# A four-layer graph network on eight cores: the first transposed adjacency on ScalarE's queue, two small operations on VectorE, and new orders of loads and instructions

### What does this kernel compute?

```python
x = layernorm(x + L0(x, adj)); x = layernorm(x + L1(x, adj))
x = layernorm(x + L2(x, adj)); x = layernorm(x + L3(x, adj, mask=adj))

# L0: degree norm, gate
norm  = (adj.sum(-1) + 1e-6) ** -0.5
f_hom = (adj @ ((x @ theta) * norm)) * norm
gate  = sigmoid(x @ W_t + b_t)
out   = elu(gate * f_hom + (1 - gate) * (x @ W_h))
# L1: GIN
out = relu(((1 + eps) * x + adj @ x) @ W1 + b1) @ W2 + b2
# L2: 1x1 conv, 17-tap conv, nearness messages, GRU
x_conv = relu(bn2(conv17(relu(bn1(conv1(x))))) + x)
A = exp(-dist(s, s)) * adj;  x_nmp = A @ relu(x @ w_msg.T + b_msg)
out = gru([x_conv, x_nmp], x)
# L3: 8-head attention, edge bias adj * W_e, masked by adj
out = softmax(q k / 4 + edge_bias, masked) @ v @ W_o.T
```

### Which lines change?

ScalarE issues the first transposed adjacency on its own queue before all else. SyncE's loads come in another order. The last norm's two epsilons go from GpSimd to VectorE. `near_edges(0)` moves from GpSimd to VectorE (the other three stay). The addition for `one_eps` is taken out of `fold_norms` into `shift_eps` and has its own semaphore, and `fold_norms` comes later. GpSimd makes the first mask at the start. On every engine calls are reordered; the lists are cut here to the front and two later places.

```diff
             # SyncE
+            load_rows()
             load_adj(0)
             load_xT(0)
-            load_rows()
             load_consts(0, D, "w0_hom")
             load_consts(D, START["ident"], "w0_het")
             load_consts(START["ident"], LAYER_START, "front_const")
-            load_adjT(0)
+            load_adj(1)
+            load_x(0)
             load_xT(1)
-            load_adj(1)
+            load_adjT(1)
             load_xT(2)
             load_xT(3)
-            load_x(0)
             load_adj(2)
-            load_x(1)
-            load_adjT(1)
             load_adj(3)
             load_consts(LAYER_START, SPLIT_START, "layer_const")
             load_adjT(2)
+            load_x(1)
             load_split(0)
             load_split(1)
+            load_split(2)
             load_conv2()
-            load_split(2)
+            load_adjT(3)
             load_x(2)
             load_x(3)
-            load_adjT(3)
             # GpSimd
             def scaled_ident():
-                pool.wait_ge(ready["setup_dve"], 1)
+                pool.wait_ge(ready["one_eps"], 1)
...
             def last_layer_norm(t):
-                pool.wait_ge(moments_ready[3], T * LAST + t + 1)
-                pool.tensor_scalar(var_eps[3][:, t:t + 1], moments[3][:, t, 1:2], EPS, None, ALU.add).then_inc(var_eps_ready[3], 1)
                 pool.wait_ge(var_eps_ready[3], BATCH + t)
...
             degree_norm(0)
-            batch_norm_roots()
+            masks(0)
             scaled_ident()
+            self_loops(0)
             degree_norm(1)
-            self_loops(0)
             layer_norm(0, 0)
             degree_norm(2)
+            degree_norm(3)
+            batch_norm_roots()
+            residual_bias(0)
...
             split_conv2(3)
-            masks(0)
+            masks(1)
+            layer_norm(1, 1)
             residual_conv(0)
-            layer_norm(1, 1)
-            near_edges(0)
...
             # ScalarE
+            def issue_first_edges():
+                act.dma_start(adjT_in[:, 0].rearrange("p t n -> p (t n)"), adjT[0]).then_inc(loaded["adjT"][0], 16)
...
+            issue_first_edges()
+            round_rows()
             degree(0)
-            round_rows()
             front_hom(0)
             front_het(0)
+            degree(1)
             front_gate(0)
-            degree(1)
...
             # VectorE
+            def near_edges(n):
+                dve.wait_ge(ready["near"], n + 1)
+                dve.wait_ge(loaded["adjT"][n], 16)
+                wait(dve, "nmp_p", n)
+                dve.tensor_tensor(nearT[:], near[:], adjT_in[:, n].rearrange("p t n -> p (t n)"), ALU.mult).then_inc(ready["nearT"], 1)
...
+            def shift_eps():
+                dve.wait_ge(ready["front_const"], 16)
+                dve.tensor_scalar(one_eps[:], const("eps"), 1.0, None, ALU.add).then_inc(ready["one_eps"], 1)
+
             def fold_norms():
                 dve.wait_ge(ready["front_const"], 16)
-                free(dve.tensor_scalar(one_eps[:], const("eps"), 1.0, None, ALU.add))
                 dve.wait_ge(ready["bn_rstd"], 1)
...
                 dve.bn_aggr(moments[3][:, t], stats[3][:, t]).then_inc(moments_ready[3], 1)
+                dve.wait_ge(moments_ready[3], T * LAST + t + 1)
+                dve.tensor_scalar(var_eps[3][:, t:t + 1], moments[3][:, t, 1:2], EPS, None, ALU.add).then_inc(var_eps_ready[3], 1)
...
             clear()
             split_rows()
-            fold_norms()
+            shift_eps()
+            setup_edges()
             front_mix(0)
...
             gin_norm(0)
-            setup_edges()
             front_norm(1)
+            split_x2T(0)
+            fold_norms()
             split_weights(1)
-            split_x2T(0)
...
             # TensorE
-            warm(13)
-            warm(1)
-            warm(1)
-            project_hom(0)
-            warm(1)
-            warm(1)
-            project_het(0)
-            front_aggregate(0)
-            project_het(1)
-            project_hom(1)
+            warm(11)
             warm(1)
             warm(1)
             warm(1)
             warm(1)
+            warm(1)
+            warm(1)
+            project_hom(0)
+            project_het(0)
+            front_aggregate(0)
+            warm(1)
+            project_hom(1)
+            project_het(1)
             project_het(2)
             warm(1)
             front_aggregate(1)
+            warm(1)
+            project_hom(2)
             gin_aggregate(0)
-            project_hom(2)
             gin_hidden(0)
...
             gates_near(1)
-            update(1)
             turn_x2(2)
             turn_weights(0, 2)
+            update(1)
             scores(0, 3)
...
```

More of the change, by code:

```diff
@@ L222, in gnn_stack_kernel @@
         products = """
-            w0_hom w0_het front_const layer_const conv2_loaded w_hi w_lo conv2_hi conv2_lo setup_dve setup_chain minus_half minus_we minus_ident bn_var bn_rstd stored
+            w0_hom w0_het front_const layer_const conv2_loaded w_hi w_lo conv2_hi conv2_lo setup_dve one_eps setup_chain minus_half minus_we minus_ident bn_var bn_rstd stored
             rows row_hi row_pair idle eps_ident adj_diag deg deg_eps norm hom_p het_p hom_in het gate_tanh agg0 hom_het gated mixed mixed_exp relu_part
@@ L418, in _ @@
             degree_norm(0)
-            batch_norm_roots()
+            masks(0)
             scaled_ident()
+            self_loops(0)
             degree_norm(1)
-            self_loops(0)
             layer_norm(0, 0)
             degree_norm(2)
+            degree_norm(3)
+            batch_norm_roots()
+            residual_bias(0)
             self_loops(1)
             self_loops(2)
-            residual_bias(0)
             layer_norm(0, 1)
-            degree_norm(3)
             layer_norm(1, 0)
@@ L435, in _ @@
             split_conv2(3)
-            masks(0)
+            masks(1)
+            layer_norm(1, 1)
             residual_conv(0)
-            layer_norm(1, 1)
-            near_edges(0)
+            residual_conv(1)
             layer_norm(2, 0)
-            residual_conv(1)
+            near_edges(1)
             layer_norm(0, 2)
-            masks(1)
-            near_edges(1)
             residual_bias(2)
+            self_loops(3)
             layer_norm(1, 2)
-            self_loops(3)
             layer_norm(2, 1)
             residual_conv(2)
+            near_edges(2)
             layer_norm(0, 3)
+            residual_bias(3)
             masks(2)
-            residual_bias(3)
-            near_edges(2)
             edge_bias(2, 6)
@@ L458, in _ @@
             residual_conv(3)
-            layer_norm(3, 0)
-            near_edges(3)
             masks(3)
             edge_bias(3, 0)
+            near_edges(3)
+            edge_bias(3, 1)
+            layer_norm(3, 0)
             layer_norm(2, 3)
-            edge_bias(3, 1)
             edge_bias(3, 2)
@@ L660, in keep_oT @@
                 act.activation(oT_all[:], att[:, 0:N], ACT.Copy).then_inc(ready["oT_all"], 1)
+            issue_first_edges()
+            round_rows()
             degree(0)
-            round_rows()
             front_hom(0)
             front_het(0)
+            degree(1)
             front_gate(0)
-            degree(1)
-            front_het(1)
             front_exp(0)
@@ L671, in _ @@
             degree(2)
+            degree(3)
             front_gate(1)
-            front_gate(2)
+            front_het(1)
             keep_hT(0)
+            front_hom(2)
+            front_het(2)
             front_exp(1)
             hidden(0)
-            front_hom(2)
-            degree(3)
             split_weights(0)
-            front_het(2)
             split_weights(1)
-            front_het(3)
+            split_weights(2)
             front_hom(3)
@@ L686, in _ @@
             split_conv2(1)
-            messages(0)
[L688 to L693, removed]
+            keep_hT(1)
+            split_conv2(2)
+            conv1_out(0)
+            hidden(1)
+            front_gate(2)
+            front_gate(3)
+            split_conv2(3)
+            squares(0)
+            messages(0)
             round_factors(0)
-            split_weights(2)
             nearness(0)
+            front_het(3)
             conv_out(0)
@@ L701, in _ @@
             reset_gate(0)
+            seed(0, 0)
             candidate(0)
@@ L704, in _ @@
             conv1_out(1)
-            front_gate(3)
             squares(1)
@@ L708, in _ @@
             keep_x3T(0)
-            messages(1)
             nearness(1)
@@ L712, in _ @@
             round_queries(0)
-            seed(0, 0)
             seed(0, 1)
+            messages(1)
             keep_values(0)
-            exponentials(0, 0)
-            keep_hT(2)
             seed(0, 2)
             seed(0, 3)
+            keep_hT(2)
+            exponentials(0, 0)
+            exponentials(0, 1)
             hidden(2)
             round_nmpT(1)
-            exponentials(0, 1)
```

(127 more changed lines are left out.)

### What does the profiler show before the change?

The page is one execution under the profiler, slowest core; times in us unless marked ns, Lnnn a source line. Parts: engine busy times, 40 slices in busy tenths (PEclk is TensorE's granted clock), DMA queues, the critical chain, the costliest instruction groups (busy, mean ns, idle before and its releaser), DMA issues.

```text
span 144.9 us, 3281 instructions; the slowest of 8 cores (143.9 to 144.9 us)
## 1 busy us (share of the span) xinstructions
PE 133.8 (92%) x1102; PEld 112.9 (78%) x1102; DVE 100.3 (69%) x365; ACT 98.2 (68%) x229; POOL 69.2 (48%) x100
## 2 busy tenths in 40 slices
PE   6999788999899999999999999999999999899960
PEld 2475666899899987998997789999959987689530
DVE  6147567429579878989869188797785886397462
ACT  3448286992456668999996999997938755636520
POOL 2346785999304092130385902015760039998213
PEclk9999999999999999999999999999999999999998
DMA  4889997000000000000000000000010000000111
GB/s 109 160 232 274 328 297 264 14 0 0 7 0 0 0 0 5 0 0 2 5 0 0 7 0 0 0 5 2 0 36 5 0 0 0 0 5 2 41 36 36
DMA packets 4196, 6.78 MB, mean 47 GB/s; under 512 B 466, under 2 KB 2516, under 8 KB 4052
## 3 DMA queue, kind: packets, MB, share of 16 engines
q1 hardware_dynamic: 4180, 6.57, 15.5%
HBM read 6.05 MB, written 0.52 MB: 45 GB/s over the span
## 4 chain that ended last, share of the span: by engine, by line
PE 60%; POOL 11%; ACT 6%; DVE 6%; DMA 6%; issue 5%; SPq 4%; POOLq 0%; DVEq 0%; ACTq 0%
PE layer_bank_b L1382 11%; PE turn_bank L1522 8%; DMA adjT_in<-in_adjT 6%; PE att_bank L1549 5%; PE score_bank L1498 5%; POOL conv_lo L354 3%; SPq L251 3%; PE layer_bank_a L1413 3%; POOL mask L374 3%; PE node_bank L1337 2%; PE turn_bank L1528 2%; POOL nearT L391 2%; PE node_bank L1270 2%; PE node_bank L1344 1%; PE turn_bank L1312 1%
## 5 line engine op out<-in xcount | busy, mean ns | idle before, releaser
L319 POOL TENSOR_SCALAR var_eps<-moments 128x2 f32<-128x2 f32 x15 | 4.0, 270 | 51.3 <-DVE moments L897 51.0
L1058 DVE CUSTOM_DVE_ANT_0 weights<-score_bank,mask 128x256 f32<-128x256 f32 x44 | 16.2, 420 | 5.8 <-issue 4.1
L622 ACT ACTIVATE score_bank<-adj_in,minus_we 128x512 f32<-128x512 f32 x22 | 14.9, 692 | 4.3 <-DVE lowest L1058 4.3
L1522 PE MATMUL turn_bank<-consts,weights 128*128 128x128 f32 x112 | 17.1, 275 | 0.6 <-DVE lowest L1058 0.4
L630 ACT ACTIVATE weights<-weights,lowest 128x256 f32<-128x256 f32 x32 | 14.0, 508 | 0.9 <-DVE lowest L1058 0.9
L1522 PEld LDWEIGHTS turn_bank<-consts,weights 128*128 128x128 f32 x112 | 12.5, 140 | 2.1 <-issue 1.5
L366 POOL TENSOR_TENSOR edge<-edge,mask 128x512 f32<-128x512 f32 x10 | 11.7, 1168 | 0.8
L321 POOL TENSOR_TENSOR rstd<-var_eps,minus_half 128x2 f32<-128x2 f32 x15 | 11.0, 736 | 1.3
L639 ACT ACTIVATE weightsT<-turn_bank 128x512 f32<-128x512 f32 x12 | 7.2, 598 | 6.4 <-PE turn_bank L1528 6.2
L1382 PE MATMUL layer_bank_b<-c_lo,conv_hi 128*128 128x256 f32 x68 | 9.6, 288 | 0.0
L1277 PE MATMUL layer_bank_c<-idle 128*128 128x512 bf16 x27 | 8.3, 438 | 1.3 <-POOL idle L324 1.3
(11 more groups left out here) (266 smaller groups left out, 411.2 us busy)
## 6 DMA issues: line engine op xcount, KB each, us to landing
weightsT<-in_conv SPq DMA_DIRECT2D x1, 1088.0 KB, 12.7
adj_in<-in_adj SPq DMA_DIRECT2D x4, 256.0 KB, 6.6
adjT_in<-in_adjT SPq DMA_DIRECT2D x4, 256.0 KB, 8.5
xT_in<-in_xT SPq DMA_DIRECT2D x4, 128.0 KB, 5.7
x_in<-in_x SPq DMA_DIRECT2D x4, 128.0 KB, 9.7
consts<-in_packed SPq DMA_DIRECT2D x1, 512.0 KB, 8.7
consts<-in_packed SPq DMA_DIRECT2D x1, 384.0 KB, 10.1
out<-result SPq DMA_DIRECT2D x3, 128.0 KB, 1.7
```

The costliest lines, as they stand in the source:

```text
L622: act.activation(score_bank(a, h)[:], adj_in[:, a].rearrange("p t m -> p (t m)"), ACT.Copy, scale=minus_we[:, h:h + 1]).then_inc(ready["se ...
L1058: dve.tensor_tensor_reduce(out=weights[:, h % GH, cols], in0=score_bank(a, h)[:, cols], in1=bias[:, cols], scale=1.0, scalar=HUGE, op0=ALU ...
L1522: last = pe.matmul(turn_bank(a, h)[:, k * N + t * P:k * N + (t + 1) * P], weights[:, h % GH, t * N + k * P:t * N + (k + 1) * P], const("id ...
```

### How fast was the old version?

| | |
|---|---|
| median of 3 runs | 146.62 us (146.48 to 146.64) |
| the profiled execution | 146.82 us, span of its slowest core 144.9 us |
| spans of the 8 cores | 143.9 to 144.9 us |
| busy: PE, PEld | 133.8 (92%), 112.9 (78%) |
| busy: DVE, ACT, POOL | 100.3 (69%), 98.2 (68%), 69.2 (48%) |
| chain that ended last | PE 60%, POOL 11%, ACT 6%, DVE 6%, DMA 6%, issue 5% |
| HBM read | 6.05 MB |

### Did it help?

The kernel now needs 1.8% more time.

| | before | after |
|---|---|---|
| median | 146.55 us (146.45 to 146.64) | 148.99 us (148.78 to 150.16) |
| ratio | | 1.0179, 95% interval 1.0139 to 1.022 |
| profiled execution: time, span of the slowest core | 146.82, 144.9 us | 149.12, 147.2 us |
| busy PE, DVE, ACT, POOL | 133.8, 100.3, 98.2, 69.2 us | 136.2, 104.3, 98.3, 66.4 us |

The account below looks back on a forecast made before the run. The prediction took TensorE as the bound from about 38 us, with gains only in the transfer-bound front and the tail: 146.6 - 0.7 - 0.2 - 0.4 = 145.3 us, range 144.2 to 146.6.

Parts of the forecast that it names:

- TensorE has work nearly all the time from 38 us on: From about 38 us to the last three slices TensorE is busy, so only time gained before or after that counts.
- The front gains 0.7 us, by the loads: Before about 38 us, bound by transfers: the second transposed adjacency and layer weights land earlier, gaining 0.7 us.
- the strongest way to the other side: Second graph's x lands 1,000 KB later, first adjacency shares bandwidth: front 1 us later, 147.0 us; chance of slower 0.12.
- The nearness product off GpSimd gains 0.2 us: Nearness product and its mask leave GpSimd, where the product ended at 37.44 us as TensorE ran out of work: 0.2 us.
- The tail gains 0.4 us: At the end, the second epsilon no longer separates GpSimd's two powers (0.31 us), plus a tenth off the first handover: 0.4 us.
- The middle's new orders count as zero: The shuffled orders in the middle of the kernel could not be priced and were put at zero.

### Why was the prediction wrong?

The main cause of the outcome: the change moves the folding of the batch norms (eight small VectorE operations) from the start of VectorE's list, where GpSimd was idle, to just ahead of the first conv, where GpSimd splits the conv weights in operations of 1.2 us. VectorE's operations with two tensors in SBUF (the core's on-chip memory) are held there for one GpSimd operation each: three took 1.19 to 1.25 us instead of 0.16. ScalarE, which needs their result, started the first 1x1 conv output at 30.39 us, and TensorE stood idle for 2.19 us. The same fold in the same place, with forms that are not held, made the kernel 145.65 us instead of 148.99 (this is what "without the collision" means below), and the late fold alone, put into the kernel before, made that 150.61 instead of 146.59.

This is what the Trainium skill's page "SBUF — State Buffer" says in its section "Who interferes with whom": a VectorE instruction with two SBUF inputs contends with a GpSimd instruction that reads SBUF, and whoever comes second is blocked until the other has finished. The traces agree, 1.19 to 1.25 us beside GpSimd's 1.26, against 0.14 to 0.16 with GpSimd idle. The kernel before shows the other order, VectorE first and GpSimd held behind it:

```profile
25.25 0.95 DVE L889 TENSOR_TENSOR w_lo<-consts,w_hi 128x768 fp32r<-128x768 f32 x1
```
```profile
25.41 1.62 POOL L415 TENSOR_TENSOR x_b<-x,consts 128x256 f32<-128x256 f32 x1 [1.44 <-DVE x L902]
```

In the changed kernel, without `w_lo` beside it, the same GpSimd operation takes 0.64 us.

Point by point:

- *TensorE has work nearly all the time from 38 us on, so what counts is the front and the tail.* Right, and it is why a loss at 30 us stays to the end: the first 17-tap products came 2.17 us later (31.55, 29.38), the slowest core ended 2.3 us later.
- *The front gains 0.7 us, by the loads.* This step failed. It counted landings alone and did not look at what the reordered lists set side by side; the moved fold had no term in the sum and no place in the sentence on the strongest way to the other side. The loads themselves did their part: the second graph's aggregate started 1.0 us earlier (14.28, 15.32). But the products behind it need the first graph's norm, which was applied at 15.32 us as before (15.31), and the hidden product came only 0.24 us earlier (17.70, 17.94). Without the collision the conv began 0.41 us earlier (28.97, 29.38). So 0.7 was too much by 0.3 us; the collision added 2.6 us on top (31.55, 28.97). A small misreading stands beside it: for 14.5 to 25.3 us the page has 328, 297 and 264 GB/s, not 297 to 328; the sum does not change by it.
- *The nearness product off GpSimd gains 0.2 us.* Too small. It takes 0.68 us on VectorE instead of 1.40 on GpSimd, and without the collision it is 7.65 us from the first 17-tap products to the nearness sums instead of 8.19: 0.54 us, together with the mask moved away and the new order around it.
- *The tail gains 0.4 us.* Right: with the epsilons on VectorE the two powers run back to back. From the start of the last attention sums to the end it gained 0.37 us (9.06, 9.43).
- *The middle's new orders count as zero.* Near enough. Of the 1.3 us by which the slowest core is earlier without the collision (143.6, 144.9), the conv's earlier start has 0.41, the stretch to the nearness sums 0.54, and 0.31 comes behind the start of the last projection (4.90 instead of 5.21 us).
- *The way to the other side: x of the second graph lands late and the early adjacency takes bandwidth.* It did not happen. VectorE took that x without a wait at 17.41 us, and where GpSimd was held back until the fold was done, issuing the first adjacency by SyncE again made the kernel slower by 0.74 us (147.55, 146.81). The first graph did start later (norm of the degrees at 5.78 instead of 4.68 us), and had made it up by its own layer norm (15.32, 15.31).
- *What no term had: TensorE's clock.* Behind the 2.19 us of idle the granted clock was 0.76 of full from 31.5 to 38 us in the slowest core and stayed at 1.00 in four of the eight. The pass of the 17-tap conv took 8.69 us there instead of 7.29. The full clock is 2.4 GHz and the other level 1.2, so 0.76 is a mean over both. The slowest core without the fall had a span of 145.9 us, the slowest with it 147.2, and the slowest of the kernel before 144.9. About half of the 2.3 us thus goes with the clock; that is an estimate, since the first of these cores also began the conv 0.3 us sooner (31.24, 31.55). The fall itself goes with the idle stretch: without the collision all eight cores stayed at 1.00 from 26 to 40 us.

The forecast of 145.3 us is close to what the change does once its collision is taken out, 145.65. That does not save it: the kernel as changed contains the collision, and its rows were there to be read. The page before shows GpSimd 9 or more tenths busy in the three slices from 25.4 to 36.2 us (the eighth to the tenth), and the diff moves two-tensor operations into that stretch:

```profile
POOL 2346785999304092130385902015760039998213
```

### What carries over to other kernels?

When a diff moves small VectorE operations, look up what GpSimd does in the new place, and count one whole GpSimd operation for each link of the chain that has two tensors in SBUF, as long as GpSimd is at work (here three; the last two found it finished). Where they must stay there, give the second operand as a scalar of each partition and keep one column; that was worth 3.3 us here, while a wait that holds GpSimd back brought 2.2, since GpSimd's later work then came late. And price an idle stretch of TensorE with the clock behind it: on the slowest core 2.2 us of idle cost 1.4 us more, while on four others the clock stayed.

### What did the runs show of the hardware?

- The hold does not need a second tensor. One tensor of 128x2 with a constant took 1.23 us beside GpSimd; two operations of 128x1 took 0.14 and 0.15. A second operand given as a scalar of each partition, read from SBUF, did not cause a hold in operations of one column (0.20 to 0.22 us). The Trainium skill's page "VectorE: DVE Perf Modes" describes, in its section "Mode 2×_2P — use both read ports for one tensor", a mode for one SBUF tensor that takes both read ports, for an outermost dimension that isn't 1 and is even, or odd and the same in input and output; two columns fit that, and a single column has no such dimension. That this mode was entered is not shown by the traces, only the times are.
- A hold lasts one GpSimd operation and not the whole run of them. Three GpSimd operations stood back to back, 3.77 us from 26.16 on, so by their mean they ended near 27.42, 28.67 and 29.93; the three held ones ended at 27.50, 28.74 and 29.95: three links, three holds.
- The same idle stretch of TensorE was followed by a lower granted clock in four cores and not in the other four, in one execution: 0.63 and 0.65 from 30 to 34 us in cores 2 and 5, 0.80 and 0.68 in cores 3 and 6, 1.00 in cores 0, 1, 4 and 7.
- A hold is not shown as a wait. The profile has it as a long operation with nothing ahead of it; only the mean of the same form elsewhere (0.16 us) gives it away.
